# Selective-scan state slots with their halves interleaved, and one GpSimd multiply by C for a whole slot

## What was changed

A slot of `state` is laid out as two pairs of rows, in which element t of half 0 and element t of half 1 lie side by side: [2, T, 2] in place of [4, T], with block j at [j % 2, :, j // 2]. ScalarE writes, VectorE scans and TensorE reads a block at a step of two elements (8 bytes). GpSimd's two operations for a unit, of 1,024 elements each, become one of 2,048 over the whole slot, contiguous, with `c_rep` repeated twice innermost and twice outermost. It waits for the scans of both halves. The number of operations of the other engines is the same.

```diff
--- before.py
+++ after.py
@@ -251,7 +251,7 @@
         wp_sb = sb("wp_sb", [P, EC, DC, P])
         wq_sb = sb("wq_sb", [P, 2, 1024])
 
-        state = sb("state", [P, STATE_RING, JC, T])
+        state = sb("state", [P, STATE_RING, 2, T, 2])
         c_rep = sb("c_rep", [P, ROW_RING, T])
         ud_rep = sb("ud_rep", [P, 2, JC, 2, T])
 
@@ -290,7 +290,7 @@
         wxp_sb = [sz[:].rearrange("p c t -> p (c t)")[:, 2 * T:2 * T + EC * (P + N + RANK)].rearrange("p (c r) -> p c r", c=EC)
                   for sz in sz_sb]
 
-        at_setup = state[:].rearrange("p s j t -> p (s j t)")
+        at_setup = state[:].rearrange("p s i t h -> p (s i t h)")
         wmod_sb = at_setup[:, 0:6 * T].rearrange("p (k n) -> p k n", k=DC)
         silu_c = xa[:, 0, 0:DC * BATCH].rearrange("p (k b) -> p k b", k=DC)
         mod_sb = at_setup[0:BATCH, 6 * T:9 * T]
@@ -901,7 +901,7 @@
                     pe.matmul(y_ps[:], skip_w[:, c, :], xc_sb[d][:, c, :], start=True, stop=False)
                 pe.wait_ge(was_read, read_done(at, unit))
                 for j in range(JC):
-                    mm = pe.matmul(y_ps[EG * j:EG * (j + 1), :], over_nn, state[:, k % STATE_RING, j, :],
+                    mm = pe.matmul(y_ps[EG * j:EG * (j + 1), :], over_nn, state[:, k % STATE_RING, j % 2, :, j // 2],
                                    start=False, stop=(g == NG - 1))
                 mm.then_inc(summed, 1)
 
@@ -1075,7 +1075,7 @@
                 if h == 0:
                     act.wait_ge(summed, slot_free(at, unit))
                 for j in (2 * h, 2 * h + 1):
-                    ins = act.activation(state[:, unit % STATE_RING, j, :], ud_rep[:, nth % 2, j, 1, :], ACT.Exp,
+                    ins = act.activation(state[:, unit % STATE_RING, j % 2, :, j // 2], ud_rep[:, nth % 2, j, 1, :], ACT.Exp,
                                          scale=a_neg[:, d, c, j, g:g + 1])
                 ins.then_inc(decayed, 1)
 
@@ -1263,7 +1263,7 @@
                     dve.wait_ge(dve_driven, dve_drives(at, unit, h))
                 else:
                     dve.wait_ge(pe_driven, pe_drives(at, unit, h))
-                flat = state[:, unit % STATE_RING, 2 * h:2 * h + 2].rearrange("p j t -> p (j t)")
+                flat = state[:, unit % STATE_RING, :, :, h].rearrange("p i t -> p (i t)")
                 dve.tensor_tensor_scan(flat, flat, driven[:, q % DRIVE_RING].rearrange("p j t -> p (j t)"), 0.0,
                                        ALU.mult, ALU.add).then_inc(scanned, 1)
 
@@ -1288,14 +1288,12 @@
         def _(pool):
             pool.sem_inc(was_read, 2 * ROW_RING)
 
-            def read(at, q):
-                unit, h = q // 2, q % 2
-                pool.wait_ge(scanned, of_body(at, HALVES, q + 1) + DRIVE_RING)
-                if h == 0:
-                    pool.wait_ge(c_in[unit % ROW_RING], c_loaded(at, unit))
-                part = state[:, unit % STATE_RING, 2 * h:2 * h + 2]
-                pool.tensor_tensor(part, part, c_rep[:, unit % ROW_RING, :].unsqueeze(1).to_broadcast([P, 2, T]),
-                                   ALU.mult).then_inc(was_read, 1)
+            def read(at, unit):
+                pool.wait_ge(scanned, of_body(at, HALVES, 2 * unit + 2) + DRIVE_RING)
+                pool.wait_ge(c_in[unit % ROW_RING], c_loaded(at, unit))
+                part = state[:, unit % STATE_RING]
+                rows = c_rep[:, unit % ROW_RING, :].unsqueeze(1).unsqueeze(3).to_broadcast([P, 2, T, 2])
+                pool.tensor_tensor(part, part, rows, ALU.mult).then_inc(was_read, 2)
 
             def step(at, part, name):
                 done = pool_side.sem
@@ -1372,8 +1370,7 @@
                     if unit % 2 == 0 and (at.kind in SCAN_PARTS if ahead < UNITS else at.has("next")):
                         make_v(at, ahead)
                     if at.kind in SCAN_PARTS:
-                        read(at, 2 * unit)
-                        read(at, 2 * unit + 1)
+                        read(at, unit)
                     side(at, unit)
 
             bodies(pool, body)
```

## The computation

```python
def _mamba(x, ...):                      # twice: x and x reversed in time
    ...
    dt_lo, Bm, Cm = split(xc @ W_xp.T)   # Bm, Cm: (L, N) for each batch row
    dt = softplus(dt_lo @ W_dt.T + dt_b)
    A = -exp(A_log)                      # (E, N)
    def step(h, inp):                    # h: (E, N)
        xt, dtt, Bt, Ct = inp
        dA = exp(dtt[:, :, None] * A)
        h = dA * h + (dtt * xt)[:, :, None] * Bt[:, None, :]
        y = einsum('ben,bn->be', h, Ct)
        return (h, y)
    ...
```

## The kernel as it stood

| | before |
|---|---|
| median of three runs | 12842.57 us (12838.57 to 12843.2) |
| span of the profiled execution | 12820.6 us |
| VectorE (DVE) busy | 11937.2 us, 93% of the span |
| GpSimd (POOL) busy | 11387.8 us, 89% |
| ScalarE (ACT) busy | 10827.8 us, 84% |
| TensorE (PE) busy, granted clock | 10193.9 us, 80%; 0.898 of full |

### One profiled run, no edit

One profiled execution on the slowest core, in us unless ns is written; L12 is line 12 of the kernel. 1 busy time (PEld: TensorE's weight loads), 2 busy tenths in 40 slices (PEclk: granted clock), 3 DMA queues, 4 the chain that ended last, 5 costly groups with the idle time before them and its releaser, 6 DMA issues.

```text
span 12820.6 us, 179717 instructions
## 1 busy us (share of the span) xinstructions
PE 10193.9 (80%) x51484; PEld 5804.4 (45%) x51484; DVE 11937.2 (93%) x7080; ACT 10827.8 (84%) x23460; POOL 11387.8 (89%) x5924
## 2 busy tenths in 40 slices
PE   5667878888787887878878788887878878788777
PEld 2334544445444454544445444454444545444445
DVE  5999999999999999999999999999999999999992
ACT  5788888888888898888888888888888988888882
POOL 4889999999999999999998999999999999999992
PEclk7788989899898998989989898998989989899898
DMA  2223333333333343433333333333433334333332
GB/s 87 81 85 110 124 109 125 125 105 113 115 127 114 114 126 98 130 115 119 123 108 118 112 126 122 107 118 108 128 114 118 122 105 130 111 122 119 112 109 98
DMA packets 610266, 1459.04 MB, mean 114 GB/s; under 512 B 68928, under 2 KB 110032, under 8 KB 604672
## 3 DMA queue, kind: packets, MB, share of 16 engines
q1 hardware_dynamic: 609152, 1446.18, 35.3%
HBM read 1355.09 MB, written 90.83 MB: 113 GB/s over the span
## 4 chain that ended last, share of the span: by engine, by line
PE 28%; issue 25%; ACT 18%; DVE 18%; POOL 9%; DMA 1%; DVEq 0%; SPq 0%; POOLq 0%; ACTq 0%
DVE state L1267 11%; PE driven L882 10%; POOL state L1297 7%; ACT state L1078 6%; ACT v_sb L1091 6%; PE y_ps L904 5%; PE q_ps L837 4%; DVE driven L1256 4%; PE q_ps L824 2%; PE p_ps L745 2%; PE b_ps L872 1%; PE p_ps L753 1%; PE p_ps L769 1%; ACT L1078 1%; PE p_ps L760 1%
## 5 line engine op out<-in xcount | busy, mean ns | idle before, releaser
L1297 POOL TENSOR_TENSOR state<-state,c_rep 128x1024 f32<-128x1024 f32 x4096 | 9717.2, 2401 | 979.1 <-DVE state L1267 975.9
L1267 DVE TENSOR_TENSOR_SCAN state<-state,driven 128x1024 f32<-128x1024 f32 x4096 | 9104.4, 2270 | 405.2 <-PE driven L882 352.2
L1078 ACT ACTIVATE state<-ud_rep,cols_sb 128x512 f32<-128x512 f32 x8192 | 5211.6, 710 | 2.6 <-DMA ud_rep<-ud_rows 0.4
L1091 ACT ACTIVATE v_sb<-u_t,b_t 128x128 f32<-128x128 f32 x12288 | 4064.7, 505 | 1303.2 <-PE driven L882 1299.8
L882 PE MATMUL driven<-consts_sb,v_sb 128*128 128x128 f32 x16384 | 2641.8, 314 | 1670.0 <-DVE state L1267 1624.8
L882 PEld LDWEIGHTS driven<-consts_sb,v_sb 128*128 128x128 f32 x16384 | 2130.3, 161 | 3299.2 <-DVE state L1267 2199.8
L904 PE MATMUL y_ps<-state,consts_sb 128*32 128x512 f32 x16384 | 2452.4, 674 | 313.1 <-POOL state L1297 310.9
L1256 DVE TENSOR_TENSOR driven<-ud_rep,b_ps 128x1024 f32<-128x1024 f32 x2048 | 2390.4, 1213 | 18.2 <-DMA ud_rep<-ud_rows 18.2
L837 PE MATMUL q_ps<-hid,wq_sb 128*128 128x256 f32 x7936 | 2044.5, 403 | 140.6 <-ACT hid L1056 77.3
L837 PEld LDWEIGHTS q_ps<-hid,wq_sb 128*128 128x128 f32 x7936 | 1477.3, 196 | 838.1 <-issue 649.9
L1364 POOL TENSOR_TENSOR v_sb<-u_t,b_t 128x512 f32<-128x512 f32 x1024 | 1090.0, 1064 | 38.4 <-issue 25.4
(11 more groups left out here) (141 smaller groups left out, 5538.1 us busy)
## 6 DMA issues: line engine op xcount, KB each, us to landing
c_rep<-bc_rows SPq DMA_DIRECT2D x2048, 256.0 KB, 3.0
ud_rep<-ud_rows SPq DMA_DIRECT2D x512, 512.0 KB, 4.1
wq_sb<-in_h SPq DMA_DIRECT2D x512, 512.0 KB, 3.7
wq_sb<-in_f SPq DMA_DIRECT2D x128, 512.0 KB, 4.2
wp_sb<-in_win SPq DMA_DIRECT2D x64, 512.0 KB, 4.5
dt_sb<-conv_taps SPq DMA_DIRECT2D x32, 1024.0 KB, 5.2
ud_rows<-u_pad SPq DMA_DIRECT2D x128, 256.0 KB, 3.4
ud_rows<-dt_sb SPq DMA_DIRECT2D x128, 256.0 KB, 3.5
```

Of the source, the lines that this page charges most:

```text
L1078: ins = act.activation(state[:, unit % STATE_RING, j, :], ud_rep[:, nth % 2, j, 1, :], ACT.Exp, scale=a_neg[:, d, c, j, g:g + 1])
L1091: ins = act.activation(v_sb[:, unit // 2 % V_RING, tt, :, :, n].rearrange("p j e -> p (j e)"), u_t[:, nth % 2, tt, :], ACT.Identity, scale ...
L1267: dve.tensor_tensor_scan(flat, flat, driven[:, q % DRIVE_RING].rearrange("p j t -> p (j t)"), 0.0, ALU.mult, ALU.add).then_inc(scanned, 1)
L1297: pool.tensor_tensor(part, part, c_rep[:, unit % ROW_RING, :].unsqueeze(1).to_broadcast([P, 2, T]), ALU.mult).then_inc(was_read, 1)
```

## Measured

Change in run time: +0.95%.

The changed kernel takes 12959.58 us (median of four runs, 12954.31 to 12962.87) against 12840.57 us for the kernel before: a ratio of 1.0095, with a 95% interval of 1.0081 to 1.0109. It is slower, by 0.95%.

What follows compares the result with a forecast made beforehand. VectorE was taken to bound the scan, at 5.75 of 6.26 us a unit. About 70 us of its waits were to go: 12,843 - 70, about 12,770 us, range 12,660 to 12,920 us.

Steps and rivals of the forecast that it cites:

- VectorE's operations stay as they are, so its time can fall only by its waits: VectorE: scans and products, 5.75 of 6.26 us a unit, unchanged; only waits can fall, 352 us of them for transposed input.
- One operation of 2,048 elements takes 4.1 us: GpSimd's multiply by C: halfway between 4.6 and 3.7 us, against 4.80 now; 0.7 us less a unit, 1.4 ms busy time.
- GpSimd mostly ran behind, so a shorter operation makes a slot ready earlier, and 70 us of VectorE's waits go: GpSimd waited for a scan only 896 times in 4,096; about 70 of VectorE's 352 us of waits go.
- The slack that was to absorb the delay: TensorE's wait for the scan ahead of the transposes, 1,625 us or 2.2 each, absorbs most of a 1.7 us delay.
- A step of 8 bytes costs VectorE, ScalarE and TensorE nothing: Reads and writes of the slot by these three engines at a step of 8 bytes: expected cost nothing.
- The strongest way to the other side: GpSimd takes 4.6 us, slots end 2 us later, transposes slip 0.1 us every second unit: 12,940 us; slower overall 0.28.

## Review

### Why the prediction failed

The prediction was a gain of 0.6%, to 12,770 us, with 12,920 us as its upper end. The kernel became 0.95% slower, 12,960 us.

**The main cause**, with about half of the loss, is on VectorE, the bounding engine, and not in the part of it that the change touches. A VectorE side operation that reads two SBUF operands does not run beside GpSimd's multiply; it waits until that one has ended (a product of 1.23 us, started 0.29 us behind a multiply of 4.08 us, took 4.88). With GpSimd's instruction at 4.1 us in place of 2.4, the operations of VectorE that meet it wait up to 3.7 us: the product for o_sb rose from 1.85 to 4.43 us on average, and six groups of such operations from 368 to 454 us. That is 87 of the 89 us by which VectorE's busy time grew, while the span grew by 140. With these operations reading one SBUF operand in both kernels, GpSimd's long instruction left in, the change costs 62 us (0.49%) in place of 119 (0.95%). So about half of the loss hangs on these waits. A second way of removing them gave less: with the long instruction cut into two of half the length, the six groups fell back to 374 us, but the loss only from 0.95 to 0.74%, as VectorE's idle time rose and each slot was finished 0.23 us later.

**The other half** is VectorE's idle time, 51 us of more in the changed kernel and 57 us where VectorE's side operations read one SBUF operand in both kernels. Three things can be behind it, and no run separates them. The first is the late start: GpSimd begins when both halves are scanned, and a slot is finished at least 4.1 us after its last scan, where 2.4 us was possible. TensorE, which sums the slot between the transposes that VectorE scans next, waits for GpSimd 2,009 us in place of 954 (matmul and weight-load rows added, which overlap in part). That lateness can cost much is shown: with GpSimd's first half held back to the second scan, and nothing else changed, the kernel took 13,077 us, 1.9% more; there a slot was finished 4.8 us after its last scan, later than in the changed kernel. The second is ScalarE, which writes at a step of 8 bytes: with that alone the kernel before took 35 us (0.27%) more. With ScalarE writing contiguously in the changed kernel, VectorE's wait for the transposes fell from 391 to 355 us, but VectorE then had to wait for both halves' exponentials (47 us in place of 5), and the time stayed. The third is TensorE's read at that step. The layout without the late start and without the long instruction, but with GpSimd at a step too, already lost 0.88%. How the other half divides among the three stays open.

Point by point:

- *VectorE's operations stay as they are, so its time can fall only by its waits.* This is the step that failed: side operations that read two SBUF operands were put at no change, and they took 87 us more. It looked at the scans and the products into `driven`, which indeed kept 2.27 and 1.21 us, and left out the side operations, though the trace of the kernel before had the sign: the xa operation at 2.87 us in one line and 1.50 us in another, and at 2,048 elements a median of 4.33 us above a least of 2.29. The Trainium skill, "SBUF — State Buffer", section "Who interferes with whom", states the rule: VectorE and GpSimd share a pair of SBUF ports, an instruction with two SBUF inputs contends with one of GpSimd that reads SBUF, and the second to issue blocks for the whole of the first. The trace agrees: a product of 1.23 us, started 0.29 us behind a GpSimd instruction of 4.08 us, took 4.88. The same section has the one-operand reduction free of it, and here it stayed at 1.19 to 1.22 us.
- *One operation of 2,048 elements takes 4.1 us.* Right: the median is 4.10, the mean 4.15 us. In the old layout, with C never repeated innermost, one operation of 2,048 took 4.60 us, so the gain comes from the innermost repeat.
- *GpSimd mostly ran behind, so a shorter operation makes a slot ready earlier, and 70 us of VectorE's waits go.* Wrong in sign. GpSimd now catches up and then has to wait for the second scan, 2,158 us in place of 976, and where it waits it ends later than before. VectorE's wait for the transposes rose from 352 to 391 us; the 70 us that were to go had no row behind them. The slack that was to absorb the delay, TensorE's wait for the scan ahead of the transposes, fell from 1,625 to 1,346 us, and the delay was still not absorbed everywhere. Part of the 38 us of more can be ScalarE's and TensorE's step, not the late start.
- *A step of 8 bytes costs VectorE, ScalarE and TensorE nothing.* Right for VectorE's scan (2,270 ns in both). Wrong for ScalarE, whose exponentials rose from 710 to 756 ns, 253 us more of busy time, and for TensorE's sums, whose median rose from 617 to 637 ns. ScalarE's step alone cost the kernel before 0.27%, 35 us, and perhaps as much here, which would be a third of the loss; what TensorE's cost was not measured by itself.
- *The strongest way to the other side: the operation takes 4.6 us and the transposes slip, 12,940 us.* The time was near, and that was luck: the operation took 4.1 us, and half of the loss was on VectorE itself. The upper end of the range, 12,920 us, lay below this way's own time.

### What to carry to other kernels

Before two instructions of GpSimd are made into one, look through the bounding VectorE's groups for those with two SBUF operands whose median is far above their least: each of them waits out the GpSimd instruction that it meets, so a longer instruction costs the bounding engine even where GpSimd itself gains. Here such waits were worth more than the change hoped for: with these operations on one operand the kernel before took 0.7% less, at values that are no longer the model's. An operation that now waits for two producers in place of one has lost its head start, and in a pipeline with fixed instruction orders that can cost more than the work it saves: one multiply for a whole slot in the old layout, 0.2 us shorter than the two, made the kernel 1.8% slower, over half of it idle time of VectorE. An edit that takes a suspected cost away can bring a wait of its own, so look at the waits before clearing the suspect. Busy time taken off an engine that does not bound the kernel is worth nothing until a wait of the bounding engine is seen to hang on it.

### What the runs showed of the hardware that was not expected

- The wait of VectorE for GpSimd is whole, not shared bandwidth: a product of 1.23 us by itself ended 1.09 us after the end of GpSimd's instruction in both kernels, whether that took 2.4 or 4.1 us. GpSimd waits too: its longest multiply fell from 6.01 to 4.16 us when VectorE's side operations read one SBUF operand.
- ScalarE writing 512 float32 at a step of 8 bytes took 756 ns in place of 710; TensorE's sums, reading the slot at that step, 637 in place of 617 in the median, the same in each run with the step, and in each without it (the mean is no guide: it reached 697 ns in a run without the step); GpSimd's multiply of 1,024 elements at that step 2,432 in place of 2,371 in the median. VectorE's scan took 2,270 ns either way.
- GpSimd's multiply of two float32 tensors took 4.60 us for 2,048 elements with C repeated outermost, and 4.15 us with C repeated twice innermost.
